# Weight-split chunks placed inside two matmul stages of a kernel's start-up

## The edit

The split of `wt` is cut into chunks that stand in VectorE's program behind each round's eviction of `tokens`; they are loaded into two new slots above the other tiles (8840 and 9864 of `a32`). The rounds of `tokens` alternate between `psB` and `psA`, and TensorE waits for the eviction two rounds back in place of the last one. The split of `wd` is cut in the same way and stands behind each round's eviction of `val`, in the old slots. The order after that, with `w1` chunks 0 and 1 ahead of the evictions of `vw`, stays.

```diff
+        def wt_chunk(c):
+            slot = 8840 + (c % 2) * 1024
+            if _wt_slot_last[c % 2] > 0:
+                W("sync", vch, _wt_slot_last[c % 2])
+            sm = spl if c % 2 == 0 else spl2
+            vd = dma("sync", ap32(slot, 1024), wt_d[c * 128:(c + 1) * 128, :], sm)
+            W("vector", sm, vd)
+            op("vector", lambda v_, c=c, sl=slot:
+               v_.tensor_copy(ap16(A_wth + c * 1024, 1024), ap32(sl, 1024)))
+            vv = op("vector", lambda v_, c=c, sl=slot:
+                    v_.tensor_tensor(ap16(A_wtl + c * 1024, 1024), ap32(sl, 1024),
+                                     ap16(A_wth + c * 1024, 1024), ALU.subtract), v2t)
+            _wt_slot_last[c % 2] = vv
+            return vv
...
         for c in range(8):
+            pso = psB if c % 2 == 0 else psA
+            if _tk_evac[c % 2] > 0:
+                W("tensor", v2t, _tk_evac[c % 2])
...
-                o = psB[:, e * 128: e * 128 + LT]
+                o = pso[:, e * 128: e * 128 + LT]
...
-            if c < 7:
-                W("tensor", v2t, v)
+            _tk_evac[c % 2] = v
+            wt_chunk(c)
         tok_evac_done = P.val(v2t)
+        wt_ready = tok_evac_done
...
-        wt_ready = split_weight(wt_d, 1024, A_wth, A_wtl)
+        def wd_chunk_stage(c):
+            slot = C_stage + (c % 2) * 4096
+            if _slot_last[c % 2] > 0:
+                W("sync", vch, _slot_last[c % 2])
+            else:
+                W("sync", vch, _wt_slot_last[c % 2])
...
             _vt_evac[d % 2] = vv
+            wd_splits.append(wd_chunk_stage(d))
         vt_mm_done = P.val(t2v)
+        wd_ready = P.val(vch)
...
-        wd_ready = split_weight(wd_d, 1024, A_wdh0, A_wdh0 + 8192)
+        l0z = P.val(vch)
...
         W("tensor", v2t, wd_ready)
+        W("tensor", v2t, l0z)
```

More of the change, by code:

```diff
@@ L269, in build @@
                    bm_d.rearrange("e r c -> r e c"), ld_c)
+        _wt_slot_last = [0, 0]
+        def wt_chunk(c):
[12 more added lines that the diff above has]
+            return vv
         W("tensor", ld_c, v_ld)
         tok_mm_done = None
+        _tk_evac = [0, 0]
         for c in range(8):
+            pso = psB if c % 2 == 0 else psA
+            if _tk_evac[c % 2] > 0:
+                W("tensor", v2t, _tk_evac[c % 2])
             for e in range(NEXP):
@@ L283, in build @@
             W("vector", t2v, v)
-            src = psB[:, 0:768].rearrange("p (e x) -> p e x", x=128)[:, :, 0:LT]
+            src = pso[:, 0:768].rearrange("p (e x) -> p e x", x=128)[:, :, 0:LT]
             dsth = ap16(A_tkh0 + c * EL, EL).rearrange("p (e l) -> p e l", l=LT)
@@ L328, in build @@
         W("sync", v2t, vb1)
-        wt_ready = split_weight(wt_d, 1024, A_wth, A_wtl)
+        wd_splits = []
+        def wd_chunk_stage(c):
[4 more added lines that the diff above has]
+                W("sync", vch, _wt_slot_last[c % 2])
+            sm = spl if c % 2 == 0 else spl2
+            vd = dma("sync", ap32(slot, 1024), wd_d[c * 128:(c + 1) * 128, :], sm)
+            W("vector", sm, vd)
+            op("vector", lambda v_, c=c, sl=slot:
+               v_.tensor_copy(ap16(A_wdh0 + c * 1024, 1024), ap32(sl, 1024)))
+            vv = op("vector", lambda v_, c=c, sl=slot:
+                    v_.tensor_tensor(ap16(A_wdh0 + 8192 + c * 1024, 1024), ap32(sl, 1024),
+                                     ap16(A_wdh0 + c * 1024, 1024), ALU.subtract), v2t)
+            _slot_last[c % 2] = vv
+            return vv
         W("tensor", v2t, wt_ready)
```

## The computation

```python
h = x + layernorm(attn(layernorm(x)))            # linear attention with a gate
out = h + layernorm(ffn(layernorm(h)))
# in ffn, E=6 experts, L=100 tokens each, C=1024; independent of x:
tokens = einsum('elr,erc->elc', A, B)            # A (6,100,16), B (6,16,1024)
val    = einsum('elc,dc->eld', tokens, wt_w) + wt_b
# used by linearity: delta_f @ wd_w.T = attn @ (val @ wd_w.T)
```

## Where the time went without the edit

| what | us |
|---|---|
| median of 3 runs | 2872.12 |
| profiled execution | 2872.99 |
| its span, slowest core | 2871.4 |
| TensorE busy in the span | 2585.1 |
| first eviction of `tokens` begins | 29.53 |
| L349 begins | 96.65 |
| L349's 51.10 us end | 147.75 |
| third round of L426 begins, for 32.78 | 199.96 |
| first x tile's load begins on the chain | 305.05 |

### Profiler output for the unedited kernel

The page is one execution under the profiler, slowest core; times in us unless marked ns, Lnnn a source line. Parts: engine busy times, 40 slices in busy tenths (PEclk is TensorE's granted clock), DMA queues, the critical chain, the costliest instruction groups (busy, mean ns, idle before and its releaser), DMA issues.

```text
span 2871.4 us, 34763 instructions; the slowest of 8 cores (2860.7 to 2871.4 us)
## 1 busy us (share of the span) xinstructions
PE 2585.1 (90%) x12914; PEld 1178.7 (41%) x12914; DVE 1333.5 (46%) x2155; ACT 601.8 (21%) x1125; POOL 52.3 (2%) x102
## 2 busy tenths in 40 slices
PE   3652699999999999999999999995999999999996
PEld 2321244444444444444444444442444444444442
DVE  3353244353443534435344353433555665655554
ACT  0001111111111111111111111111333333333333
POOL 0000000000000000000000000000000000000000
PEclk9976799999999999999999999997999999999998
DMA  1244101000000000100001000014001101101110
GB/s 41 77 161 183 44 15 30 15 16 29 16 30 15 18 28 16 30 15 21 24 15 30 15 21 25 16 30 152 28 33 45 45 30 45 45 34 41 45 38 30
DMA packets 27222, 113.90 MB, mean 40 GB/s; under 512 B 6443, under 2 KB 6732, under 8 KB 25261
## 3 DMA queue, kind: packets, MB, share of 16 engines
q1 hardware_dynamic: 16062, 67.12, 7.8%
q0 software_dynamic: 10416, 36.17, 3.2%
q10 hardware_dynamic: 576, 8.39, 0.8%
HBM read 68.67 MB, written 42.85 MB: 39 GB/s over the span
## 4 chain that ended last, share of the span: by engine, by line
PE 76%; DVE 10%; ACT 5%; DMA 4%; issue 4%; DVEq 1%; SPq 0%; ACTq 0%; POOL 0%; POOLq 0%
PE psA L548 13%; PE psA L592 12%; PE psA L574 12%; PE psA L990 7%; PE psA L791 7%; PE psB L561 6%; PE psB L574 6%; ACT a L874 2%; PE psB L623 2%; PE psB L620 2%; DVE stats L813 2%; PE psA L349 2%; PE psA L426 1%; PE psA L641 1%; DVE a L395 1%
## 5 line engine op out<-in xcount | busy, mean ns | idle before, releaser
L548 PE MATMUL psA<-a 128*128 128x512 bf16 x1536 | 385.7, 417 | 15.3 <-DVE a L646 15.3
L574 PE MATMUL psA<-a 128*128 128x512 bf16 x1536 | 394.2, 379 | 0.0
L592 PE MATMUL psA<-a 128*128 128x512 bf16 x1536 | 337.1, 379 | 0.0
L864 PE MATMUL psA<-a 128*128 128x512 bf16 x1536 | 336.7, 379 | 0.0
L548 PEld LDWEIGHTS psA<-a 128*128 128x128 bf16 x1536 | 160.3, 106 | 241.6 <-issue 95.9
L574 PE MATMUL psB<-a 128*128 128x512 bf16 x768 | 228.4, 379 | 0.0
L574 PEld LDWEIGHTS psA<-a 128*128 128x128 bf16 x1536 | 150.5, 98 | 181.0
L592 PEld LDWEIGHTS psA<-a 128*128 128x128 bf16 x1536 | 147.9, 98 | 187.0 <-issue 13.6
L791 PE MATMUL psA<-a 128*128 128x512 bf16 (+1 forms) x1536 | 221.6, 290 | 0.0
L864 PEld LDWEIGHTS psA<-a 128*128 128x128 bf16 x1536 | 148.4, 98 | 177.5
L990 PE MATMUL psA<-a 128*128 128x512 bf16 (+1 forms) x960 | 214.3, 381 | 5.6 <-ACT a L915 2.5
(11 more groups left out here) (152 smaller groups left out, 2392.7 us busy)
## 6 DMA issues: line engine op xcount, KB each, us to landing
a<-x SPq DMA_DIRECT2D x32, 512.0 KB, 4.0
hscr<-a POOLq DMA_DIRECT2D x32, 512.0 KB, 4.9
a<-hscr SPq DMA_DIRECT2D x32, 512.0 KB, 3.3
out<-a POOLq DMA_DIRECT2D x32, 512.0 KB, 2.9
a<-w SPq DMA_DIRECT2D x4, 2048.0 KB, 9.3
a<-w ACTq DMA_DIRECT2D x4, 2048.0 KB, 8.2
a<-wt SPq DMA_DIRECT2D x8, 512.0 KB, 4.4
a<-wd SPq DMA_DIRECT2D x8, 512.0 KB, 3.7
```

What stands on the lines that cost most here:

```text
L548: t.matmul(o, l, r, start=False, stop=False))
L574: t.matmul(o, l, r, start=False, stop=b), t2v if last else None)
L592: r=rhs, b=stp: t.matmul(o, l, r, start=False, stop=b),
L864: r=rhs, a=stt: t.matmul(o, l, r, start=a, stop=False),
```

## Forecast, written ahead of the run

It left the row loop, almost all of the span, untouched and counted TensorE's start-up waits for VectorE: 34.5, 20.8 and 2 us sum to 57 less, 2815; it took 2817 for late loads, between 2807 and 2834.

## On the chip

The edit saved 2.1% of the run time.

The kernel now takes 2814.4 us (median of 10 runs), against 2873.49 us for the kernel before in the same sessions: a ratio of 0.9794, 95% interval 0.9783 to 0.9805. That is 59 us less, and the interval lies across the bound of 2%. (Both kernels have some executions in which the cores of a die are granted a lower clock; they are in the medians of the text and are left out of the ratio.) The profiled execution took 2813.99 us, its slowest core 2812.4 us. That core is core 7, while before it was core 5. On all eight cores the stages moved in the same way: L349 began between 94.61 and 97.17 us before and begins between 60.77 and 63.60 us after, 33.2 to 35.5 us earlier on the same core. The mean span of the eight cores fell less than that of the slowest, from 2865.2 to 2808.7 us, by 56.5.

What follows compares the result with a forecast made beforehand.

Steps and rivals of the forecast that it cites:

- the larger chance to a gain within 2%: Whole kernel: chance 0.58 for a time within 2%, against 0.40 for faster by over 2% and 0.02 for slower.
- The split of `wt`, 34.5 us: Start-up, tokens stage: rounds of 3.9 us on VectorE bring the `val` matmuls from 96.65 to some 62 us, 34.5 less.
- That a load may take over 5 us at no cost: Loads of `wt` in the tokens stage: each may take over 5 us from its release and no longer costs anything.
- The other side: Start-up: contending `wt` loads stall VectorE every round, a later `w1` load loses the third term; about 35 us gained, 2837.
- the 2 us that were added to the sum for late loads: First rounds of the start-up: loads that come late move the forecast from 2815 to 2817 us.
- The split of `wd`, 20.8 us: Ahead of the `vw` matmuls: the split fits inside `val` rounds, TensorE's wait falls from 26.2 to 5.4 us, gaining 20.8.
- `vw`, "I allow 2 us": `vw` stage: an earlier `w1` load covers nearly all the first evictions' wait, but TensorE's clock probably still halves; 2 us gained.

## Afterwards

### Why the prediction was right, and where a term of it was off

The main cause of the gain: VectorE's splitting of two weights no longer stands between TensorE's stages but beside TensorE's matmuls, and its waits for their loads are gone. TensorE waited 26.2 us ahead of the `vw` matmuls, and 30.8 us ahead of the `val` matmuls:

```profile
L349 PE MATMUL psA<-a 128*128 128x512 bf16 (+1 forms) x384 | 51.1, 298 | 30.8 <-DVE a L321 30.8
```

After the change it waits 5.6 us ahead of `vw`, and the tokens stage with the split of `wt` in it takes 32.3 us from its first eviction, where tokens and then `wt` took 67.1. With the `wt` half alone the kernel took 2838.2 us, 34.0 less; with the `wd` half alone 2847.6, 24.5 less; with both 2814.4, 59 less than 2873.5.

The prediction said 2817 us, between 2807 and 2834, and its sum was 57 us less. It held in direction, size and range. That the sum came so near is in part luck: the term of `wt` was about 1.5 us too large between the two profiled cores, and that of `vw` 3.4 too small. It gave the larger chance to a gain within 2%; the gain is 2.06%, with an interval of 1.95 to 2.17, so neither side of that bound is shown.

- **The split of `wt`, 34.5 us: right.** It was reckoned from a round in which VectorE, with two evictions and one chunk, needs 3.9 us and TensorE 2.9. The trace has 3.90 us in seven of the eight rounds and 4.30 in one. `val` begins 33.05 us earlier between the two slowest cores, 33.2 to 35.5 on the same core, and this half alone gave 34.0 us. About 28 us of it come from the place of the chunks and 7 from the second PSUM tile: with the chunks in place and one tile the round is 4.84 us and the kernel takes 2821.5. The first eviction began at 31.29 us, where the prediction reckoned from 29.5; the load of B ahead of it took 6.97 us in place of 5.92 between these cores (6.25 on the same core before).
- **That a load may take over 5 us at no cost: right.** VectorE waited 12.9 us for loads of `wt` before and for none after. The other side, that VectorE would wait for a load in every round, didn't come about, and the 2 us that were added to the sum for late loads weren't needed. Loads were never most of the cost: with four loads of `wt` moved ahead and the split left in its place the kernel took 2865.4 us, 6.7 less.
- **The split of `wd`, 20.8 us: right.** The wait shrank from 26.2 to 5.6 us, the reckoned 5.4 of last eviction, last chunk and memsets (2.5, 2.0 and 0.9 in the trace) and a little between them.
- **`vw`, "I allow 2 us": too small.** The stage shrank by 5.4 us, from 58.8 to 53.4. The prediction saw that the `w1` load would start before the `val` matmuls end (it said about 2 us before; it was 1.1), and that the clock would still fall in the gap. It counted neither that TensorE's wait of 2.6 us for the first `vw` eviction would go altogether, nor that a second fall of the clock goes with it. That fall cost 1.5 us: the 144 matmuls behind the wait took 32.78 us on this core, and 31.25 on cores 2, 3 and 4, where the clock didn't fall. With the `w1` load held back behind the memsets a wait of 5.9 us and the second fall came back, and the kernel took 2820.4 us. The rest, about 1.3 us, is a shorter slow stretch at the start of the stage (5.2 us before, 3 after). That part isn't shown to come from the change: from core to core that stretch varies between 2.8 and 6.0 us before and between 2.9 and 5.7 us after.

The slowest core gained more here than most. On the six cores whose traces hold all 240 matmuls the `vw` stage, waits included, took 56.1 to 59.7 us before and 53.3 to 54.8 after, 1.8 to 5.3 us less on the same core. The three with the second fall of the clock before (1, 5 and 7) had the three longest spans, so the loss of that fall is part of why the slowest core gained 59.0 us and the mean of the eight 56.5.

The clock shows in the windows of the kernel before (core 5; stretch, length, busy (instructions) of PE, PEld, DVE, ACT, POOL, granted clock, DMA share, GB/s):

```profile
176.00:180.00 4.00, 4.00 (x13) 1.51 (x12) 0.00 (x0) 0.00 (x0) 0.00 (x0) 0.60 0.94 279
180.00:184.00 4.00, 4.00 (x20) 1.81 (x19) 2.99 (x2) 0.00 (x0) 0.00 (x0) 1.00 0.98 283
...
196.00:200.00 4.00, 1.42 (x8) 0.48 (x7) 3.44 (x4) 0.00 (x0) 0.00 (x0) 0.96 0.82 262
200.00:204.00 4.00, 4.00 (x12) 1.49 (x13) 2.37 (x2) 0.00 (x0) 0.00 (x0) 0.61 0.65 266
204.00:208.00 4.00, 4.00 (x21) 1.80 (x19) 0.00 (x0) 0.00 (x0) 0.00 (x0) 1.00 0.00 0
```

and of the kernel after (core 7):

```profile
118.00:120.00 2.00, 0.00 (x0) 0.00 (x0) 1.79 (x3) 0.00 (x0) 0.00 (x0) 1.00 0.93 393
120.00:122.00 2.00, 0.83 (x3) 0.31 (x4) 0.41 (x3) 0.00 (x0) 0.00 (x0) 0.69 0.85 295
122.00:124.00 2.00, 2.00 (x6) 0.73 (x5) 1.56 (x1) 0.00 (x0) 0.00 (x0) 0.50 0.78 205
124.00:126.00 2.00, 2.00 (x10) 0.92 (x9) 1.90 (x2) 0.00 (x0) 0.00 (x0) 0.96 0.92 369
```

Before, `vw` ran at half clock from its start at 173.9 to about 179 us, and again from 200 to about 203 us: 13 and 12 matmuls in 4 us in place of 20. After, the only slow stretch is from 121 to about 124 us. These windows give about 8 us at half clock before and 3 after; half of that difference is 2.5 us, near the 2.8 us that the busy time fell. The Trainium skill, "TensorE: Matmul & The Clock Gate", section "What's actually happening", names the two states, 1.2 GHz when idle and 2.4 GHz when busy; the trace agrees (6 matmuls in 2 us at 0.50 and 10 in 2 us at 0.96, each count taking in those that a window cuts).

### What to carry to other kernels

When one engine prepares a weight while another stands still, and the other then works while the first is nearly idle, cut the preparation into pieces and put one piece behind each eviction of the stage ahead. Here it cost nothing where evictions and piece together were shorter than the stage's round (4.5 of 6.4 us in the `val` stage); where they were longer, in the tokens stage, the preparing engine's round of 3.9 us set the pace, and a second PSUM tile was needed for it (4.84 us a round with one). Add up that engine's work per round before you move it, and look what the earlier end lets start: here a load that began ahead of the matmuls' end gave another 4 to 6 us in the next stage. Moving loads alone can give only the part that waited for loads: 12.9 us here, of which four loads moved ahead gave 7.

### What the runs showed of the hardware that wasn't expected

**The granted clock at the start of the trace isn't the clock of the matmuls there.** The record of granted clock reads 1.00 from the first instruction on, but the first matmuls of `val` run as at half clock. Windows of the kernel after, with L388 starting at 63.60 us:

```profile
64.00:66.00 2.00, 2.00 (x10) 0.90 (x9) 0.40 (x2) 0.00 (x0) 0.86 (x2) 1.00 0.75 225
66.00:68.00 2.00, 2.00 (x10) 0.90 (x9) 0.00 (x0) 0.00 (x0) 0.35 (x1) 1.00 1.08 422
68.00:70.00 2.00, 2.00 (x11) 0.94 (x10) 0.00 (x0) 0.00 (x0) 0.00 (x0) 1.00 0.88 374
70.00:72.00 2.00, 2.00 (x17) 1.10 (x16) 0.00 (x0) 0.00 (x0) 0.00 (x0) 1.00 0.99 422
```

10 or 11 matmuls in 2 us and then 17, with the record at 1.00 throughout: full speed begins near 70 us, some 6 us into the stage. In the kernel before (core 5), L349 starts at 96.65 us and the counts in stretches of 2 us from 98 us on are 9, 15 and 19, so that full speed came after 3 to 4 us. Until the first recorded change of the clock, the count of matmuls tells more than the record. The Trainium skill, "TensorE: Matmul & The Clock Gate", section "Seeing it yourself", says that these events of the trace have been seen to be unreliable; the trace agrees for this stretch.

The longer slow start doesn't show as an effect of the change. On core 5 after the change L388 starts at 61.13 us and 19 matmuls stand in the 2 us from 64 on, and its stage got shorter (51.10 to 50.40 us). Over the six cores whose traces hold all its matmuls the stage took 50.6 to 51.6 us before and 50.4 to 52.0 after; the +0.91 us in the table lies in this scatter between cores.

**Gaps of nearly the same length cost the clock on some cores and not on others.** In the kernel before, core 5 waited 2.6 us within the `vw` stage and began the third round at 199.96 us with the clock falling (0.96 in the stretch to 200 us, 0.61 in the next). Core 7 waited 2.8 us and core 1 4.7 us, and theirs fell too; core 2 waited 2.7 us and core 3 3.2 us, and theirs stayed at 1.00. The groups and the third round of core 3, and then of core 7:

```profile
L426 PE MATMUL psA<-a 128*128 128x512 bf16 (+1 forms) x240 | 54.2, 389 | 29.9 <-DVE a L321 26.7 <-DVE a L431 3.2
199.23 31.25 PE psA L426 x144
```

```profile
L426 PE MATMUL psA<-a 128*128 128x512 bf16 (+1 forms) x240 | 55.9, 398 | 29.1 <-DVE a L321 26.3 <-DVE a L431 2.8
200.38 32.59 PE psA L426 x144
```

The same 144 matmuls take 31.25 us without the fall and 32.6 to 32.8 with it. So a wait of 2.6 us cost 4.1 on core 5, and one of 3.2 us cost no more than itself on core 3. Why it falls on one core and not on another stays open; no run was made for it.
